# First score column made from the query and key stages with 32-row products; first pair of columns in a new order

**Trace summary.** How to read it: one execution, slowest core, us unless ns; L and a number is a source line. 1 busy time by engine, 2 the same in 40 slices (tenths; PEclk the granted TensorE clock), 3 DMA queues, 4 the chain that set the end, 5 groups by cost and what they waited for, 6 DMA issues and landing times.

```text
span 720.5 us, 16561 instructions; the slowest of 8 cores (714.8 to 720.5 us)
## 1 busy us (share of the span) xinstructions
PE 584.6 (81%) x5137; PEld 503.9 (70%) x5137; DVE 553.9 (77%) x1130; ACT 244.7 (34%) x323; POOL 432.4 (60%) x440
## 2 busy tenths in 40 slices
PE   0094656445448899899999999999999999999887
PEld 0094546434447777788888878888888788888766
DVE  4777677777875667788888878888888879887756
ACT  0000121000001244545445545454455455544433
POOL 2031222121113657888889888988898888885442
PEclk9999999999999899999999999999999999999989
DMA  8999999999952765857877768687687787775823
GB/s 271 346 341 332 330 343 327 346 331 341 343 196 51 190 145 152 188 153 181 203 193 185 189 191 194 179 224 171 177 205 182 201 185 191 193 174 147 206 73 107
DMA packets 66923, 156.25 MB, mean 217 GB/s; under 512 B 10515, under 2 KB 19322, under 8 KB 58634
## 3 DMA queue, kind: packets, MB, share of 16 engines
q1 hardware_dynamic: 59926, 151.08, 73.5%
q10 hardware_dynamic: 6624, 3.51, 1.8%
q0 software_dynamic: 288, 0.59, 0.3%
HBM read 93.82 MB, written 10.47 MB: 145 GB/s over the span
## 4 chain that ended last, share of the span: by engine, by line
PE 42%; SPq 22%; DMA 13%; POOL 8%; issue 6%; DVE 5%; ACT 3%; ACTq 0%; DVEq 0%; POOLq 0%
SPq L371 15%; PE psum L1362 12%; DMA xs<-x_groups 9%; PE psum L1422 6%; PE psum L1402 6%; POOL key_sums L645 5%; PE psum L1384 4%; PE psum L1373 4%; PE psum L1438 3%; SPq L346 3%; PE psum L1469 2%; SPq L354 2%; DMA rsum_all<-rsum_rows 2%; ACT probs L745 2%; PE psum L1354 1%
## 5 line engine op out<-in xcount | busy, mean ns | idle before, releaser
L931 DVE BATCH_NORM_STATS2 gn_stats<-xs 128x6 f32<-128x512 f32 x256 | 158.0, 681 | 54.9 <-DMA xs<-x_groups 54.7
L1016 DVE TENSOR_REDUCE psum<-psum 128x2 f32<-128x512 f32 x256 | 165.0, 690 | 40.1 <-PE psum L1402 39.7
L745 ACT ACTIVATE probs<-psum 128x1024 f32<-128x1024 f32 x128 | 131.1, 1026 | 98.2 <-PE psum L1422 98.1
L645 POOL TENSOR_TENSOR key_sums<-probs 128x1024 f32<-128x1024 f32 x58 | 138.2, 2391 | 17.6 <-ACT probs L745 17.6
L1276 PE MATMUL psum<-tile_dev,mean_weight 128*128 128x8 f32 x128 | 36.4, 358 | 77.1 <-POOL tile_square L560 77.1
L1402 PE MATMUL psum<-ks,qs 97*128 97x256 f32 x512 | 85.8, 288 | 6.2 <-DVE psum L1016 3.4
L1276 PEld LDWEIGHTS psum<-tile_dev,mean_weight 128*128 128x128 f32 x128 | 32.9, 317 | 81.6 <-issue 81.6
L1422 PE MATMUL psum<-qs,ks 99*128 99x256 f32 x512 | 82.3, 283 | 3.5 <-ACT probs L745 2.2
L1402 PEld LDWEIGHTS psum<-ks,qs 97*128 97x128 f32 x512 | 74.8, 191 | 14.6 <-issue 9.8
L558 POOL TENSOR_SCALAR tile_dev<-gn_stats,gn_pilot 128x8 f32<-128x8 f32 x64 | 19.8, 309 | 108.2 <-DVE gn_stats L931 91.3
L1422 PEld LDWEIGHTS psum<-qs,ks 99*128 99x128 f32 x512 | 70.2, 191 | 6.3 <-issue 6.0
(11 more groups left out here) (188 smaller groups left out, 1355.1 us busy)
## 6 DMA issues: line engine op xcount, KB each, us to landing
xs<-x_groups SPq DMA_DIRECT2D x64, 1024.0 KB, 28.4
qs<-stage_q SPq DMA_DIRECT2D x180, 128.0 KB, 2.6
ks<-stage_k SPq DMA_DIRECT2D x180, 128.0 KB, 2.6
xt<-x_own SPq DMA_DIRECT2D x17, 512.0 KB, 4.9
rsum_all<-rsum_rows SPq DMA_DIRECT2D x31, 256.0 KB, 3.8
xb<-x_own SPq DMA_DIRECT2D x15, 512.0 KB, 5.9
out<-xb SPq DMA_DIRECT2D x15, 512.0 KB, 3.7
rsum_rows<-rsum ACTq DMA_DIRECT2D x31, 64.0 KB, 2.2
```

The costliest lines, as they stand in the source:

```text
L645: nc.gpsimd.tensor_tensor(key_sums[:, m, :, :], probs[:, m, 0, :, :], probs[:, m, 1, :, :], ALU.add)\
L745: nc.scalar.activation(probs[:, unit // 2, unit % 2, :, :].rearrange("p g q -> p (g q)"), scores.rearrange("p b n -> p (b n)"), ACT.Exp).t ...
L931: last = nc.vector.bn_stats(gn_stats[:, j, n, :], xs[:, j % STAT_BUFFERS, n * STAT_CHUNK:(n + 1) * STAT_CHUNK])
L1016: nc.vector.tensor_reduce(neg_max(c)[:, :, unit + 4 * h], sm_psum[:, h, :].rearrange("p (q k) -> p q k", q=NQ), X, ALU.max, negate=True).t ...
```

**Timings so far.**

| what | value |
|---|---|
| time, median of 3 (lowest to highest) | 721.85 us (721.18 to 723.16) |
| the profiled execution: its own time, its span | 722.04 us, 720.5 us |
| spans of the eight cores | 714.8 to 720.5 us |
| PE, DVE, POOL, ACT busy | 81%, 77%, 60%, 34% |
| chain that ended last: PE, SP's DMA queue, DMA | 42%, 22%, 13% |
| mean of one 128x512 reduction for the maxima (256 of them) | 690 ns |
| mean of one exponential over 128x1024 | 1026 ns |

**Reference program.**

```python
m_norm = layernorm(group_norm(x)) * ln_w + ln_b          # (B, s, i, c)
q, k, v = (to_heads(m_norm @ w.T) for w in (wq, wk, wv)) # 8 heads of 32
gate = sigmoid(to_heads(m_norm @ wg.T + bg))
logits = einsum('bihqd,bihkd->bihqk', q, k) / sqrt(32)
logits = where(pair_mask, logits, -1e9)
attn = softmax(logits)                                   # over k
o = einsum('bihqk,bihkd->bihqd', attn, v) * gate
out = x + (o as (s, i, h*d)) @ wo.T + bo
```

**Change tried.** The first column's scores for the maximum no longer come from the stacks. `run_first_sm` makes them from `stage_q` and `stage_k`, where a head's 32 rows lie, in three passes and a fourth product of one row that adds the mask (`ones_all` x `mask_all`, two new arrays filled by broadcast DMAs): 64 products of which 48 have 32 rows and 16 one row, instead of 16 products of 97 rows. They run ahead of the second column's q, k and v projections. The first pair gets its own order on each engine: gates, and the transposes and projections of pair 1 that ran before the first `run_st`, now run between `run_st`, `run_sm` and weighted sums; the 24 `keep_warm` products between them are gone. ScalarE's queue issues two of the four k groups of pair 1 (groups 1 and 3), and SyncE and GpSimd have the loads and stack copies in another order. The second column's v projection goes to PSUM bank 4 (entry 6 of `job_psum`), and the second half of the gates to bank 7.

```diff
--- before.py
+++ after.py
 FIRST_BANK = {("zt", 0): 0, ("q", 0): 2, ("k", 0): 3, ("zt", 1): 1, ("v", 0): 2, ("q", 1): 0, ("k", 1): 1,
-              ("v", 1): 3, ("g", 0): 0, ("g", 1): 2}
+              ("v", 1): 6, ("g", 0): 0, ("g", 1): 1}
...
+        mask_all = nc.alloc_sbuf_tensor_at("mask_all", [P, S], F32R, offset=probs_at)
+        ones_all = nc.alloc_sbuf_tensor_at("ones_all", [P, P], F32R, offset=probs_at + S * 4)
...
+            sp.dma_start(mask_all[:, :].bitcast(F32), mask_rows[0:1, :].rearrange("c s -> (c s)").partition_broadcast(P))              .then_inc(s_first_mask, 16)
+            sp.dma_start(ones_all[:, :].bitcast(F32), ones_rows.rearrange("p n -> (p n)")[0:P].partition_broadcast(P))              .then_inc(s_first_mask, 16)
+            load_mask(1, 1)
...
+            sp.wait_ge(s_drained["q"], 2)
+            stack_column(sp, "q", 1, 0, s_first_stack[1][0])
+            stack_column(sp, "q", 1, 1, s_first_stack[1][1])
+            sp.wait_ge(s_drained["k"], 2)
+            stack_column(sp, "k", 1, 2, s_first_stack[1][2])
+            stack_column(sp, "k", 1, 3, s_first_stack[1][3])
+
             stack("q", 1, 1, 0)
             stack("q", 1, 1, 1)
+            load_x(3)
+            stack("k", 1, 1, 0)
             stack("q", 1, 1, 2)
+            stack("k", 1, 1, 2)
             stack("q", 1, 1, 3)
...
             shift_x(1)
+            make_rstd(1)
+            make_z(1)
             pool.wait_ge(s_drained["q"], 2)
             stack_column(pool, "q", 1, 2, s_first_pool[1, 2])
             stack_column(pool, "q", 1, 3, s_first_pool[1, 3])
-            make_rstd(1)
-            make_z(1)
-            scale_x(2)
-            shift_x(2)
 
             def body(pair, half, par, first, left):
                 even, odd = 2 * pair, 2 * pair + 1
                 if left == 0:
+                    return
...
+            def first_pair():
+                exps(0, 0)
+                stack_column(act, "k", 1, 1, s_first_stack[1][1])
+                exps(0, 1)
+                drain_hi("g", 0, 0, 0)
+                exps(0, 2)
+                drain_hi("g", 1, 0, 0)
+                exps(0, 3)
+                drain_hi("zt", 0, 1, 1)
+                drain_hi("zt", 1, 1, 1)
...
+                send_shift(1, 1, 0)
+                drain_hi("k", 1, 1, 1)
+                act.wait_ge(s_drained["k"], 4)
+                stack_group(act, "k", 1, 1, s_stack[1][1])
+                exps(1, 0)
+                store_rsum(0, 0)
+                stack_group(act, "k", 1, 3, s_stack[1][3])
...
             maxes(0, 0)
-            row_statistics(1)
-            drain("k", 1, 0, 0)
-            row_aggregate(1)
             maxes(0, 1)
             maxes(0, 2)
+            row_statistics(1)
+            row_aggregate(1)
             maxes(0, 3)
             split_shift(0)
-            drain("zt", 0, 1, 1)
-            drain("zt", 1, 1, 1)
+            drain("q", 1, 0, 0)
+            drain("k", 1, 0, 0)
             drain("v", 1, 0, 0)
-            drain("q", 0, 1, 1)
-            drain("q", 1, 1, 1)
+
+            def first_pair():
+                maxes(1, 0)
+                drain("zt", 0, 1, 1)
+                drain("zt", 1, 1, 1)
+                maxes(1, 1)
+                maxes(1, 2)
+                maxes(1, 3)
+                split_shift(1)
...
+            def run_first_sm(unit):
+
+
+                if unit == 0:
+                    pe.wait_ge(s_first_mask, 32)
+                    pe.wait_ge(s_drained["q"], 1)
+                    pe.wait_ge(s_drained["k"], 1)
+                rows = slice(32 * unit, 32 * unit + 32)
+                for h in range(2):
+                    if unit > 0:
+                        pe.wait_ge(s_max[h], unit)
+                    for q in range(NQ):
+                        scores = sm_psum[:, h, q * S:(q + 1) * S]
+                        for i, (a, b) in enumerate(PASSES):
+                            nc.tensor.matmul(scores, stage["q", a][rows, h, q * P:(q + 1) * P],
+                                             stage["k", b][rows, h, 0:S], start=(i == 0), stop=False)
+                        last = nc.tensor.matmul(scores, ones_all[32 * unit:32 * unit + 1, :],
+                                                mask_all[32 * unit:32 * unit + 1, :], start=False, stop=True)
+                    last.then_inc(s_sm[h], 1)
...
+            for unit in range(4):
+                run_first_sm(unit)
             run_job("q", 1, 0, 0, 0)
             run_job("k", 1, 0, 0, 0)
             run_job("v", 1, 0, 0, 0)
...
-            run_sm(0, 0, 0, 0, 0)
-            run_job("g", 0, 0, 0, 0)
-            run_sm(0, 0, 0, 0, 1)
-            run_sm(0, 0, 0, 0, 2)
-            run_sm(0, 0, 0, 0, 3)
-            run_job("g", 1, 0, 0, 0)
-            keep_warm(6)
-            run_job("zt", 0, 0, 1, 0)
-            run_job("zt", 1, 0, 1, 0)
-            keep_warm(18)
-            run_job("q", 0, 0, 1, 0)
-            run_job("q", 1, 0, 1, 0)
+
+
+            def first_pair():
+                pe.wait_ge(s_drained["v"], 1)
+                for g in range(4):
+                    wait_first(pe, 0, g)
+                run_st(0, 0, 0, 0)
+                run_job("g", 0, 0, 0, 0)
+                run_st(0, 0, 0, 1)
+                run_job("g", 1, 0, 0, 0)
+                run_st(0, 0, 0, 2)
+                run_sm(1, 1, 0, 0, 0)
+                run_job("zt", 0, 0, 1, 0)
+                run_job("zt", 1, 0, 1, 0)
+                run_sm(1, 1, 0, 0, 1)
+                run_st(0, 0, 0, 3)
+
+                pe.wait_ge(s_drained["v"], 2)
+                run_weighted(0, 0, 0, 0, 0)
+                run_sm(1, 1, 0, 0, 2)
+                run_job("q", 0, 0, 1, 0)
+                run_sm(1, 1, 0, 0, 3)
+                run_weighted(0, 0, 0, 0, 1)
+                run_job("q", 1, 0, 1, 0)
+                run_job("k", 0, 0, 1, 0)
+                run_job("k", 1, 0, 1, 0)
+                run_sums(0, 0)
+                run_sums(0, 1)
+                run_st(1, 1, 0, 0)
+                run_job("v", 0, 0, 1, 0)
+                run_st(1, 1, 0, 1)
+                run_job("v", 1, 0, 1, 0)
+                run_st(1, 1, 0, 2)
+                run_job("g", 0, 0, 1, 0)
+                run_st(1, 1, 0, 3)
+                run_job("g", 1, 0, 1, 0)
+                run_job("zt", 0, 0, 2, 0)
+                run_job("zt", 1, 0, 2, 0)
+                run_sm(2, 0, 0, 1, 0)
+                run_job("q", 0, 0, 2, 0)
+                run_sm(2, 0, 0, 1, 1)
+                run_weighted(1, 1, 0, 0, 0)
+                run_sm(2, 0, 0, 1, 2)
+                run_job("q", 1, 0, 2, 0)
+                run_sm(2, 0, 0, 1, 3)
+                run_job("k", 0, 0, 2, 0)
+                run_weighted(1, 1, 0, 0, 1)
+                run_sums(1, 0)
+                run_sums(1, 1)
+                run_job("k", 1, 0, 2, 0)
...
```

More of the change, by code:

```diff
@@ L215, in build_msa @@
         last_out = (psum[:, 1, 0:C], psum[:, 2, 0:C])
-        job_psum = [psum[:, bank, :] for bank in (6, 7, 0, 1, 2, 3)]
+        job_psum = [psum[:, bank, :] for bank in (6, 7, 0, 1, 2, 3, 4)]
         IN_SM = ((LAST - 1, 3), (LAST, 1), (LAST, 3))
@@ L282, in build_msa @@
         s_mask_row = [sem(f"s_mask_row{b}") for b in range(2)]
+        s_first_mask = sem("s_first_mask")
         s_sm = [sem(f"s_sm{h}") for h in range(2)]
@@ L442, in _ @@
             stack_column(sp, "q", 0, 3, s_first_stack[0][3])
-            sp.wait_ge(s_drained["q"], 2)
-            stack_column(sp, "q", 1, 0, s_first_stack[1][0])
-            stack_column(sp, "q", 1, 1, s_first_stack[1][1])
             load_x(2)
-            sp.wait_ge(s_drained["k"], 2)
-            stack_column(sp, "k", 1, 2, s_first_stack[1][2])
-            stack_column(sp, "k", 1, 3, s_first_stack[1][3])
             sp.wait_ge(s_shift, 1)
@@ L453, in _ @@
                              shift[NH * r:NH * (r + 1), :].bitcast(F32)).then_inc(s_shift_row, 16)
-            load_mask(1, 1)
-            load_x(3)
+            sp.wait_ge(s_drained["q"], 2)
[4 more added lines that the diff above has]
+            stack_column(sp, "k", 1, 3, s_first_stack[1][3])
             stack("q", 1, 1, 0)
             stack("q", 1, 1, 1)
+            load_x(3)
+            stack("k", 1, 1, 0)
             stack("q", 1, 1, 2)
+            stack("k", 1, 1, 2)
             stack("q", 1, 1, 3)
@@ L464, in body @@
                     return
-                if left >= 1:
+                if not first:
                     stack("k", pair + 1, 1 - par, 0)
@@ L468, in body @@
                     stack("k", pair + 1, 1 - par, 2)
-                if not first:
                     load_rsum(even - 1, 1)
-                if left >= 1 and not first:
                     stack("q", pair + 1, 1 - par, 2)
-                if left >= 1:
                     stack("k", pair + 1, 1 - par, 3)
-                if left >= 1 and not first:
                     stack("q", pair + 1, 1 - par, 3)
@@ L663, in body @@
                 if left == 0:
+                    return
```

(112 more changed lines are left out.)

**Estimate beforehand.** TensorE, almost always busy from about 290 us, makes pair 0's hand-over set the end. From 248 us, 35 us of products and 2 us of waits end pair 0 near 285 us, 3.4 us sooner: 718.4 us, range 714.0 to 723.0.

**Outcome.** New time over old: 1.0321, so slower.

The changed kernel takes 745.44 us (744.47 to 746.75) beside 722.33 us for the kernel before run along with it (both medians of four executions): slower by a ratio of 1.0321, with a 95% interval of 1.0307 to 1.0336. That is 23.1 us, and it lies outside the predicted range.

What follows compares the result with a forecast made beforehand.

Steps and rivals of the forecast that it cites:

- The end moves with the time at which pair 0 hands over to pair 1: Whole kernel: TensorE is almost always busy from about 290 us, so the end follows the hand-over, 288.4 us before.
- The first scores can start 5.1 us earlier: First column's start: without the stack wait, first scores start at 232.8 us instead of 237.9 us.
- The four units end near 242.3 us: First column's scores and maxima: units of about 2 us each, with row statistics between them, end near 242.3 us.
- The first transposed scores start near 248 us, with TensorE idle for some 3 us before: After the maxima: 1.5 us splitting and turning, some 4 us rows' DMA; transposed scores start 7.5 us earlier.
- 35 us of products and 2 us of waits from there to the hand-over: First transposed scores to hand-over: packed work from 248 us on ends pair 0 near 285 us, 3.4 us sooner.
- At worst 5 us for the clock, 724 us: Strongest contrary case: shift rows land late, clock stays low 10 us, pair 0 ends near 290 us; slower chance 0.14.

**Why the prediction was wrong.**

The prediction was 718.4 us, from 714 to 723, with the change most likely faster; the change measured 745.4 us, 23.1 us slower than 722.3 us.

The main cause is the new order of pair 0. With that order and the first scores made from the stacks as before, the kernel was 26.5 us slower than before; with the new first scores and the old order it was 5.9 us slower; the two together cost 23.1 us, so the parts do not add up, and the order is by far the larger. In the new order TensorE, whose products run in the program's order, meets ScalarE's queue at three of the four steps of the second column: transposed scores wait for exponentials that stand behind DMA issues or behind the drain of gate products that come later on TensorE. Moving the two k groups' issue from ScalarE to SyncE gave 4.1 us back, and draining the gates behind the exponentials 3.0 us more (738.3 us with both). Filling TensorE's waits in the changed kernel with 79 products that nothing reads, so that its clock stayed whole from 255 us on, gave 4.3 us back, with the filling's own cost in it.

Point by point:

- *The end moves with the time at which pair 0 hands over to pair 1.* Right: in the profiled executions the median core hands over 24.2 us later (312.8 beside 288.7 us) and takes as long from there to the end as before (430.1 beside 429.4 us).
- *The first scores can start 5.1 us earlier.* Right: 233.9 us beside 237.9 us, 4.0 us earlier on a core whose statistics ended 1.3 us later.
- *The four units end near 242.3 us.* Missed by 3.3 us, 1.1 us of it because the products began that much later than in the forecast. The last maximum ended at 245.6 us, beside 246.8 us before. The clock fell at about 238 us, in the middle of the products, and the rest ran at the lower level: a product of the later units took 0.21 us and not 0.12. Low clock was counted only for idle time later on. In the 15 us from 235 us on TensorE was busy without a break, at a mean granted clock of 0.82, 0.50 and 0.65 in three windows of 5 us.
- *The first transposed scores start near 248 us, with TensorE idle for some 3 us before.* They started at 250.7 us, and the engine was not idle: it was still at the second column's projections, which had begun late behind the slow first scores. So the front gained 4.8 us and not 7.5, less than the 6.7 us of work that moved behind it: even with the clock whole and 2.4 us of idle time as before, pair 1 would have begun at 290.4 us, beside 288.4 us before, no earlier even with the 1.3 us taken off by which this core was late (an estimate from these figures).
- *35 us of products and 2 us of waits from there to the hand-over.* This is the step that failed. The work was nearly right, though 2.2 us short by the prediction's own terms: the same stretch held 30.6 us of busy time before, and 6.6 us moved into it, which makes 37.2 us and a gain of 1.2 instead of 3.4 us. But the stretch took 64.2 us: 37.3 us of work, 16.2 us idle and, by the same sum, 10.7 us for the lower clock. The prediction took it that rearranged work stays packed. It compared amounts of work and did not set TensorE's new order beside ScalarE's and VectorE's: whether an exponential stands ahead of the drain that TensorE's next product feeds, and how many DMA issues stand in a compute queue. Two of these orders can be read from the two programs alone: the gates' drain ahead of the second column's third exponential, and the stack issue ahead of its second, 3.1 us in the trace.
- *At worst 5 us for the clock, 724 us.* The direction was right, the size was not, and the idle time was left out of it.

What stays open: with the k groups issued by SyncE and the gates drained behind the exponentials, the kernel is still 15.9 us slower than before. On its slowest core the stretch from the first column's first transposed scores to the second column's takes 29.3 us, beside 19.5 us before, and the rest up to the hand-over 25.9 us, beside 13.5 us, with the 6.7 us of moved work in it. The first of these stretches takes 28 to 30 us on the slowest core of every kernel with the new order. The changed kernel's trace shows three waits there: the first exponential stands behind three stack issues (253.5 us, though its scores were done at 251.4; 1.9 us of TensorE's time), the second column's maxima stand behind two transposes' drains (3.1 us of TensorE's time), and the shift rows are split by 273.8 us but issued at 276.6, behind a k drain (2.0 us). That these make up the rest is argued from the trace; no run took them away. The 24 `keep_warm` products that the new order leaves out, and the changed order of loads and copies on SyncE and GpSimd, were not tested apart. Nor were the filled waits and the relieved queue tried together.

The Trainium skill, on the page "TensorE: Matmul & The Clock Gate", section "HAM oscillation — how this bites in real kernels", describes waits between bursts of products that throttle the clock again. By that, the waits of pair 0 cost more than their own length; the traces agree, with the clock at 0.50 to 0.55 in three windows of 5 us among the waits (265 to 270 and 290 to 300 us) and 1.00 in the same windows where the waits were filled, which gave 4.3 us of the 23.1 back. The Trainium skill, on the same page under "Architectural detail: the array is 16× 32×32, not 1× 128×128", calls ScalarE's and VectorE's queues strictly first in, first out; the exponential at 292.2 us, 3.0 us after its scores were ready and right behind the gate's drain, agrees.

**What to carry to other kernels.**

A new order is costed by laying the queues side by side: for each wait, what stands ahead of the releasing instruction on its own engine, and what that in turn waits for. A sum of busy times says nothing of it; here the sum was right within 2.3 us and the stretch took 27 us longer than predicted. And work that is moved out of the way still has to be done: the front gained 4.8 us and 6.7 us of work moved behind it. A DMA issue in ScalarE's queue cost it its issue time here (up to 3.1 us for three copies), so it belongs behind work that others wait for.

**What was not expected of the hardware.**

The granted clock fell to 0.50 (1.2 GHz) while TensorE was busy for all of a 5 us window, with products of 32 rows and 1 row between 240 and 245 us; with the first column's scores alone changed, in the old order, it was a mean of 0.62 over 11.2 us without a gap. The Trainium skill, on the page "TensorE: Matmul & The Clock Gate", section "What's actually happening", lets the gate follow how busy the engine has lately been; by the busy time in the records this stretch was fully busy, so here the busy time of the records did not foretell the clock. With the products run over 128 rows in place of 32 (756.4 us) the clock held for some 9 us, then fell too; and three 128-row products followed by one of a single row took 0.86 us at full clock, beside 0.48 us for three of 32 rows and one of a single row. The cause of neither was isolated.
